# A fused decoder layer on one core: second half of the middle stages reordered, last norm and store on ScalarE

### Which function is being tuned?

```python
x = _layernorm(x + attn(x))                      # 16 heads, decay mask, group norm, silu gate
# state-space block, from ctx, gated by x
u = silu(conv4(in_proj @ ctx) + conv_b)
x_dbl = x_proj_w @ u                             # dt_lo (8 rows), B (16), C (16)
delta = softplus(dt_proj_w @ dt_lo + dt_proj_b)
state = state * exp(delta * A) + (delta * u) * B # over 256 tokens
y = (sum(state * C) + D * u) * silu(x)
x = _layernorm(x + y.T)
# experts
probs = softmax(x @ Wg.T); rw, sel = top_k(probs, 2); rw = rw / rw.sum()
for k in range(2):                               # e = sel[:, k], F = 896
    x1 = x @ W1.T + B1[e] (A1[e] x);  x3 = x @ W3.T + B3[e] (A3[e] x)
    h = silu(x1) * x3
    out += (h @ W2.T + B2[e] (A2[e] h)) * rw[:, k]
x = _layernorm(x + out)
```

### Which lines change?

On TensorE, `base` of step 12 is issued before the flip of x2, the logits of b before the low-rank product of nb, A1 in step 12, the routing rows and the step size within step 13, and A3 behind the spread rows; three `down` calls move. DBL and DT of nb go to bank 1. On VectorE the six conv operations move from step 9 to step 11 around the norm shift, `conv_gate` to between the two routing parts, `second_part` ahead of step 12's products, `step_sum` to the end of the stage. On ScalarE the tanh of step 11 comes before `normed`, the two copies of x2 directly behind it, and the softplus parts later. The third norm is applied by ScalarE (scale and bias, after a small shift on VectorE) in place of VectorE, and ScalarE issues every output transfer; before, SyncE issued the last one.

```diff
@@ -64,7 +64,7 @@
     th_ready=14, s_ready=14, q3_ready=14, xs_ready=7, xsum_ready=7, xs_used=14,
-    a2_ready=3, down_done=1, r3_ready=8, r3_pow=1, y_ready=2,
+    a2_ready=3, down_done=1, r3_ready=8, r3_pow=1, y_shift=1, y_ready=2,
 )
...
@@ -110,8 +110,8 @@
     _n = [_b + 1] if _b + 1 < B else []
-    STAGED += [("Z", _b)] + [("IN", n) for n in _n] + [("DBL", n) for n in _n] + [("X2", _b)] + [("DT", n) for n in _n]
-    STAGED += [(name, _b) for name in ("LG", "A1", "A3", "RT", "MK", "MD", "RW")]
+    STAGED += [("Z", _b)] + [("IN", n) for n in _n] + [("X2", _b), ("LG", _b)] + [("DBL", n) for n in _n] + [("A1", _b), ("RT", _b)]
+    STAGED += [("DT", n) for n in _n] + [(name, _b) for name in ("MK", "MD", "A3", "RW")]
 GEN = [(name, b) for name, b, _ in PRELUDE] + ROTATED + STAGED
...
@@ -128,7 +128,7 @@
 GEN_AT = [at for _, _, at in PRELUDE] + [bank_of(k, use) for k, use in enumerate(ROTATED)]
-GEN_AT += [{"X2": 1, "A1": 5, "A3": 1}.get(name, 0) for name, _ in STAGED]
+GEN_AT += [{"X2": 1, "DBL": 1, "DT": 1, "A1": 5, "A3": 1}.get(name, 0) for name, _ in STAGED]
 FILLED = {use: n + 1 for n, use in enumerate(GEN)}
...
@@ -162,7 +162,7 @@
 SUMS = [[], [0], [1], [2, 3], [4, 5], [6], [7, 8], [9, 10], [11, 12], [13, 14], [15], [], [], []]
-DOWNS = {10: (0, 1), 11: (2,), 12: (3, 4), 13: (5,)}
+DOWNS = {10: (0, 1), 12: (2, 3)}
 DOWNS_LAST = {4: (0,), 5: (1,), 8: (2,), 9: (3,), 12: (4,), 13: (5,)}
...
@@ -327,7 +327,7 @@
         r3 = keep
-        st3, ve3, mv3, rs3 = st1, ve1, mv1, rs1
+        st3, ve3, mv3, rs3, nm3 = st1, ve1, mv1, rs1, nm1
         yo = keep
...
@@ -467,11 +467,6 @@
                 sp.dma_start(ctx_sb[:], of(ctxT, b)).then_inc(sem["ctx_in"], 16)
-            def store(fb):
-                need(sp, "y_ready", fb, 2)
-                sp.dma_start(of(out, fb), yo[:]).then_inc(sem["y_out"], 16)
...
@@ -508,7 +503,6 @@
                 spread(b)
-            store(B - 1)
             need(sp, "y_out", B, 0)
...
@@ -987,10 +981,17 @@
+            def finished(fb):
+                need(act, "y_shift", fb, 1)
+                for t in range(NT):
+                    act.activation(yo[:, t], r3[:, t], ACT.Identity, bias=nm3[:, t:t + 1], scale=rs3[:, t:t + 1]
+                                   ).then_inc(sem["y_ready"], 1)
+                need(act, "y_ready", fb, 2)
+                act.dma_start(of(out, fb), yo[:]).then_inc(sem["y_out"], 16)
             def stage(b, fb, nb):
                 for n in range(len(MAIN)):
-                    if b is not None and n == 11:
-                        normed(b)
                     need(act, "xf_filled", fb, n + 1)
...
@@ -1006,33 +1007,32 @@
                     if n == 2 and fb > 0:
-                        need(act, "y_ready", fb - 1, 2)
-                        act.dma_start(of(out, fb - 1), yo[:]).then_inc(sem["y_out"], 16)
+                        finished(fb - 1)
                     if n == 4:
...
                         act.activation(keep[:], x2[:], ACT.Copy).then_inc(sem["keep_ready"], 1)
-                    if nb is not None:
-                        if n == 8:
-                            conv_input(nb)
-                        if n == 10:
-                            conv_tanh(nb)
-                        if n == 11:
-                            low_rank(nb)
-                    if b is not None and n == 12:
+                    if nb is not None and n == 8:
+                        conv_input(nb)
+                    if b is not None and n == 11:
+                        normed(b)
                         turned(b)
...
                     if nb is not None and n == 12:
-                        softplus_exp(nb)
-                    if b is not None and n == 13:
+                        conv_tanh(nb)
+                    if b is not None and n == 12:
                         weighed(b)
-                if nb is not None:
-                    softplus_log(nb)
+                    if nb is not None and n == 12:
+                        low_rank(nb)
                 if b is not None:
                     routed(b)
+                if nb is not None:
+                    softplus_exp(nb)
+                if b is not None:
                     spread(b)
...
                 if nb is not None:
+                    softplus_log(nb)
                     decays(nb, 0)
...
@@ -1041,6 +1041,8 @@
                     ratios(b)
+                if b is None:
+                    finished(fb)
...
@@ -1463,7 +1465,12 @@
                         shrink(fb, n - LAG)
-                    hidden(fb, n, n <= 1)
+                    hidden(fb, n, n <= 1 or n == 12 and b is not None)
+                    if n == len(MAIN) - 1 and b is not None:
+                        route_rows(b)
+                        if nb is not None:
+                            step_size(nb)
+                        down(fb, 4)
                     if n >= LAG:
...
@@ -1473,29 +1480,27 @@
                             token_z(b)
-                    if nb is not None:
-                        if n == 7:
-                            context(nb)
-                        if n == 11:
-                            low_rank(nb)
+                    if nb is not None and n == 7:
+                        context(nb)
                     if b is not None and n == 11:
+                        base(fb, 12)
                         flip_x2(b)
-                    if nb is not None and n == 12:
-                        step_size(nb)
                     if b is not None and n == 12:
                         logits(b)
+                        if nb is not None:
+                            low_rank(nb)
                     for m in sums.get(n, ()):
                         down(fb, m)
-                    if b is not None and n == 13:
+                    if b is not None and n == 12:
                         expert_inputs(b, "A1", A1)
-                        expert_inputs(b, "A3", A3)
                 if b is not None:
-                    route_rows(b)
+                    spread_rows(b, "MK", 0)
+                    down(fb, 5)
+                    spread_rows(b, "MD", 1)
+                    expert_inputs(b, "A3", A3)
                 shrink(fb, len(MAIN) - 1)
...
                     base(b, 1)
-                    spread_rows(b, "MK", 0)
-                    spread_rows(b, "MD", 1)
                 down(fb, FM - 1)
...
@@ -1526,12 +1531,14 @@
-            def conv(b):
+            def conv(b, i0=0, i1=2 * DC - 2):
...
                         i = 2 * k + j
+                        if not i0 <= i < i1:
+                            continue
                         if i >= 2:
...
@@ -1653,13 +1660,6 @@
                 dve.scalar_tensor_tensor(nm_[:], mv_[:, :, 0], -1.0, rs_[:], ALU.mult, ALU.mult).then_inc(sem[done], 1)
-            def norm_apply(b, src, mv_, rs_, dst, pow_, done):
-                need(dve, pow_, b, 1)
-                for t in range(NT):
-                    dve.tensor_scalar(dst[:, t], src[:, t], mv_[:, t, 0:1], rs_[:, t:t + 1], ALU.subtract, ALU.mult
-                                      ).then_inc(sem[done], 1)
...
@@ -1848,8 +1848,17 @@
                     units = SCANS[n] if b is not None else []
+                    if nb is not None and n == 11:
+                        conv(nb, 0, 2)
                     if b is not None and n == 11:
                         norm_shift(b, mv, rs, nm, "r2_pow", "r2_shift")
+                    if b is not None and n == 12:
+                        second_part(b)
+                    if b is not None and n == 13:
+                        route(b, 0)
+                        if nb is not None:
+                            conv_gate(nb)
+                        route(b, 1)
                     for i in units[:1]:
...
@@ -1875,26 +1884,18 @@
                     if n == 2 and fb > 0:
-                        norm_apply(fb - 1, r3, mv3, rs3, yo, "r3_pow", "y_ready")
+                        norm_shift(fb - 1, mv3, rs3, nm3, "r3_pow", "y_shift")
                     if n == 3 and b is not None:
                         z_gate(b)
-                    if n == 9 and nb is not None:
-                        conv(nb)
+                    if n == 11 and nb is not None:
+                        conv(nb, 2)
                     if n == 10 and b is not None:
...
                         norm_stats(b, r2, st, mv, ve, "r2_ready", 3)
-                    if n == 10 and nb is not None:
-                        conv_gate(nb)
-                    if n == 12 and b is not None:
-                        second_part(b)
-                        route(b, 0)
                     if n == 13:
                         second_input(fb, 0)
-                if b is not None:
-                    route(b, 1)
                 if nb is not None:
                     step_small(nb)
-                    step_sum(nb)
                 if b is not None:
...
@@ -1903,10 +1904,12 @@
                     masked_inputs(b, (2, 3))
+                    if nb is not None:
```

(3 more changed lines are left out.)

### Where does the old version spend its time?

How to read it: one execution, slowest core, us unless ns; L and a number is a source line. 1 busy time by engine, 2 the same in 40 slices (tenths; PEclk the granted TensorE clock), 3 DMA queues, 4 the chain that set the end, 5 groups by cost and what they waited for, 6 DMA issues and landing times.

```text
span 478.5 us, 7162 instructions
## 1 busy us (share of the span) xinstructions
PE 391.9 (82%) x2552; PEld 335.2 (70%) x2552; DVE 301.8 (63%) x643; ACT 189.8 (40%) x462; POOL 191.3 (40%) x207
## 2 busy tenths in 40 slices
PE   3776986878778557989798788979977899999993
PEld 2454765667556446889587778958776898789992
DVE  5546465675884619999236899942779993382224
ACT  3681557444424614453423635432264532131010
POOL 6015455246320454772214677131377632141221
PEclk9957899989859568999979899997989999999999
DMA  7640270000002101230300133020003300000000
GB/s 223 230 179 18 78 242 1 23 22 2 13 24 88 40 6 44 90 121 0 92 0 24 44 111 103 10 90 2 22 34 115 96 23 0 0 2 23 1 1 22
DMA packets 12339, 27.03 MB, mean 56 GB/s; under 512 B 1800, under 2 KB 3088, under 8 KB 12048
## 3 DMA queue, kind: packets, MB, share of 16 engines
q1 hardware_dynamic: 11440, 25.00, 15.8%
q10 hardware_dynamic: 864, 1.57, 1.0%
HBM read 25.39 MB, written 1.18 MB: 56 GB/s over the span
## 4 chain that ended last, share of the span: by engine, by line
PE 42%; DVE 30%; issue 14%; ACT 5%; POOL 5%; DMA 1%; SPq 1%; DVEq 0%; POOLq 0%; ACTq 0%
PE gen L1051 12%; PE xf L1051 11%; PE a2p L1051 9%; DVE ret L1597 6%; PE ret L1051 6%; DVE gen L1597 6%; DVE fth L1858 3%; PE acc L1051 3%; DVE ring L1605 2%; DVE sc L1614 2%; DVE ring L1671 2%; DVE cv L1537 2%; DMA wattn_sb<-in_wattn 1%; PE xf L1130 1%; POOL rs L598 1%
## 5 line engine op out<-in xcount | busy, mean ns | idle before, releaser
L1051 PE MATMUL xf<-am,wsplit 128*128 128x256 f32 x672 | 97.3, 296 | 0.1
L1051 PEld LDWEIGHTS xf<-am,wsplit 128*128 128x128 f32 x672 | 88.3, 197 | 2.2 <-DVE work L1869 0.5
L567 POOL TENSOR_TENSOR ring<-decay,brow 128x512 f32<-128x512 f32 x48 | 62.1, 1307 | 21.4 <-PE acc L1051 20.3
L672 POOL TENSOR_TENSOR work<-work,ratioT 128x256 f32<-128x256 f32 x28 | 20.6, 737 | 110.7 <-DVE work L1869 110.5
L1858 DVE SCALAR_TENSOR_TENSOR fth<-fth,xf 128x256 f32<-128x256 f32 x56 | 23.3, 415 | 62.2 <-ACT fth L998 62.1
L1051 PE MATMUL a2p<-work,wff_sb 128*128 128x256 f32 x224 | 60.1, 392 | 0.5 <-POOL work L672 0.5
L998 ACT ACTIVATE fth<-xf 128x256 f32<-128x256 f32 x56 | 20.9, 374 | 83.7 <-PE xf L1051 78.4
L1051 PE MATMUL xf<-x2s,wsplit 128*128 128x256 f32 x336 | 51.2, 303 | 0.4
L1051 PE MATMUL acc<-ident,ring 128*128 128x128 f32 x256 | 38.9, 281 | 12.8 <-DVE ring L1605 12.5
L1051 PEld LDWEIGHTS xf<-x2s,wsplit 128*128 128x128 f32 x336 | 45.4, 198 | 2.1 <-DVE work L1869 1.1
L1051 PEld LDWEIGHTS acc<-ident,ring 128*128 128x128 f32 x256 | 31.1, 145 | 18.6 <-DVE ring L1605 14.9
(11 more groups left out here) (278 smaller groups left out, 752.9 us busy)
## 6 DMA issues: line engine op xcount, KB each, us to landing
brow<-bc_dram SPq DMA_DIRECT2D x24, 256.0 KB, 3.6
crow<-bc_dram SPq DMA_DIRECT2D x24, 256.0 KB, 3.2
work<-in_wsp SPq DMA_DIRECT2D x3, 896.0 KB, 9.1
wff_sb<-in_wff SPq DMA_DIRECT2D x2, 896.0 KB, 7.7
am<-bc_dram SPq DMA_DIRECT2D x1, 1536.0 KB, 7.7
wattn_sb<-in_wattn SPq DMA_DIRECT2D x1, 1280.0 KB, 5.7
xT_sb<-in_xT SPq DMA_DIRECT2D x4, 256.0 KB, 2.7
wff_sb<-in_wff SPq DMA_DIRECT2D x3, 256.0 KB, 4.8
```

The costliest lines, as they stand in the source:

```text
L567: pool.tensor_tensor(ring[:, i % RING], du_of(b)[:, j].unsqueeze(1).broadcast_to([P, UN, S]), brow[:, c % 2], ALU.mult).then_inc(sem["driv ...
L672: pool.tensor_tensor(xs[:, n % 4], fq[:, m % 2], ratioT[:], ALU.mult).then_inc(sem["xs_ready"], 1)
L1051: return pe.matmul(o, l, r, skip_group_check=True, **kw)
```

### How long did it take before?

| what | value |
| --- | --- |
| time, median of 3 | 480.17 us (480.14 to 482.71) |
| profiled execution: its time, its span | 480.21 us, 478.5 us |
| PE busy (TensorE matmul) | 391.9 us, 82% |
| PEld busy (weight load) | 335.2 us, 70% |
| DVE busy (VectorE) | 301.8 us, 63% |
| ACT busy (ScalarE) | 189.8 us, 40% |
| POOL busy (GpSimd) | 191.3 us, 40% |
| granted TensorE clock, mean | 0.913 |
| chain that ended last, by engine | PE 42%, DVE 30%, issue 14%, ACT 5%, POOL 5% |

### Did it help?

New time over old: 0.9744, so faster.

The changed kernel takes 468.26 us (median, 467.27 to 469.74) against 480.15 us, medians that differ by 11.9 us. The ratio taken over all executions is 0.9744, 95% interval 0.9698 to 0.9789; taken of 480.2 us that is 12.3 us less, and the text goes by this figure. The profiled execution took 469.14 us, with a span of 467.4 us.

The account below looks back on a forecast made before the run. TensorE was taken to bound the kernel from a middle stage's last scan to the next stage's first; 11.4 + 1.3 + 2.0 - 0.7 = 14 us less gives 466 us, set at 467 for a possible lower clock; range 461 to 474 us.

Parts of the forecast that it names:

- TensorE bounds the second halves: Last scan of a middle stage to the next stage's first: TensorE sets the time; its stops, 3.6 us with b = 2, go.
- The stop brings the lower clock: Behind the 1.66 us stop for the softplus parts, b = 2: clock 0.50; removing 3.9 us of half clock was forecast.
- One new stop of 1.8 us: Low-rank waits for u behind the first routing part: about 1.0 us of small operations plus the gate's 0.69 us.
- 5.7 us were forecast for b = 1: Net gain per stage with b = 1 and 2: 3.6 us of stops and 3.9 of half clock, less the new stop.
- b = 2: 6.7 us forecast: Stage with b = 2: 5.7 us net from TensorE's stops and clock, about 1.0 us from the third norm leaving VectorE.
- b = 3: 2.3 forecast: Stage with b = 3, which has no preparation: 1.3 us, and about 1.0 us from the third norm leaving VectorE.
- The end: 0.7 forecast: Very end of the kernel: 0.7 us more for the hop to ScalarE.
- Norm off VectorE: Scan-bound half of two stages: VectorE's third norm, 1.15 us on the chain, leaves, for about 1.0 us each.
- The sum: 14 us forecast: Whole kernel: 11.4 us with b = 1 and 2, 1.3 with b = 3, 2.0 for the norm, less 0.7.
- The way to end slower: New stop before low-rank drops the clock; log, step sum and late A3 delay the next scan: 484 us.

### Why was the prediction right?

467 us was forecast and 468.26 us measured, against 480.15 us before. The mechanism was right as well: between the last scan of a middle stage and the first scan of the next, TensorE stops less, and its clock falls less. The main cause of the 12.3 us is there. From the residual (VectorE's first sum behind the scans) to the end sum (its last of the stage), TensorE's stops and the spell of half clock behind them shrank, and the three middle stages gave 2.9, 4.6 and 2.4 us; 4.0 us more came ahead of the residuals, mostly because the conv no longer stands before them. The largest single item is the stop ahead of the routing logits: with nothing but the logits' PSUM bank changed in the kernel before, this stop of 1.66 us went, the clock stayed full and the time fell by 10.0 us, to a ratio of 0.9792.

- **TensorE bounds the second halves: right from the flip of x2 on.** The forecast took every stop of TensorE there at its full length. Base of step 12 put back behind the flip in the changed kernel left a stop of about 1.1 us in each of three stages and cost 4.4 us: in the trace 3.4 us for the stops and 1.8 us for a lower clock with b = 2. Ahead of the flip the chain in the kernel before ran over VectorE's conv (1.66 us for five of its six operations) and the norm. With the conv put back there in the changed kernel, the residual came 1.6 and 1.7 us later and the kernel took 2.7 us more, a difference within the overlap of the two intervals.
- **The stop brings the lower clock: right, and it is the larger part.** The forecast had 1.9 us from eight down matmuls that took 3.76 us (1.97 us with the stop gone) and 2 us by estimate, 3.9 us together. The logits' bank alone gave 5.1 us in each stage (36.1 to 31.0 us from residual to end sum), 1.66 of stop and 3.4 of clock.
- **One new stop of 1.8 us, low-rank waiting for u behind the first routing part: right in size (1.91 us).** The sum took it at its own length and gave 466 us; one more us, to 467, stood for the lower clock that it might bring in some stage. It brought it with b = 1 (granted clock 0.63 behind it) and not with b = 2 (1.00), for 1.7 us. This is the largest error of a term: 5.7 us were forecast for b = 1, 4.5 us measured. With the conv gate ahead of the first routing part the stop fell to 0.42 us, the clock held, and the kernel took 464.24 us.
- **b = 2: 6.7 us forecast (5.7 and the norm's 1.0), 6.6 us measured.** b = 3: 2.3 forecast, 2.8 measured. The end: 0.7 forecast, 0.6 measured (6.16 to 6.72 us from the last end sum). That b = 2 fits so well is in part luck, for the same stop brought the lower clock one stage earlier.
- **Norm off VectorE, 1.0 us in each of two stages: right in the changed kernel, not in the kernel before.** With the norm put back on VectorE in the changed kernel, the trace has 0.8 and 1.2 us more ahead of the residuals of b = 2 and 3. With only the norm moved in the kernel before, the time fell by 1.7 us, but the trace has 0.7 us and nothing there, and 1.7 us from less half clock.
- **The sum: 14 us forecast, 13.3 us measured** in the two traces, over the stretches where the code differs; the start, with the same code, was 2.2 us longer in the trace after and is in no term.
- **The way to end slower, about 9 us per stage from the lower clock over 14 us of work, a late log and a late A3, did not happen.** The first scan of the next stage came 2.5 us behind the end sum, as before (2.56 us), and the lower clock came in one stage, for 1.7 us. The hand-over had room all the same: the step sum moved ahead and the Exp's table load moved into idle time gained 0.8 and 1.15 us per hand-over in the trace.

The new order and banks that took the logits' stop away in the change were not undone by themselves in the changed kernel; what this stop is worth is shown on the kernel before. Moving A3 behind the spread rows, and the order of the down calls, were not tried by themselves. The tanh of step 11 ahead of the norm, alone, gave a ratio of 1.0004.

### What carries over to other kernels?

Look at each stop of the bounding TensorE together with the granted clock behind it: 1.66 us of waiting cost 5.1 us here. Before reordering engines, ask what holds the stop; here it was a shared PSUM bank, and one word for another bank (ratio 0.9792) with one `base` call moved ahead (both: 0.9736) did as much as the whole reordering (0.9744). When small operations of one chain stand before an operation that TensorE waits for, try swapping them: that was another 5.5 us. And when a forecast of 1 or 2 us comes out, read in the trace whether its terms did: a spell of half clock is of the same size.

### What did the runs show of the hardware?

The same stop does not always bring the lower clock. In the changed kernel 1.91 us of waiting, between the same instructions, was followed by eight down matmuls of 3.46 us in the stage with b = 1 and of 1.99 us with b = 2; with only the hand-over edited it was 3.78 us with b = 2. With base of step 12 moved alone in the kernel before, 1.66 us of waiting was followed by 0.62 of the clock in one stage and 1.00 in the other. Over all traces of this case, 18 stages have a TensorE stop of 1.66 to 1.92 us between residual and end sum: in 16 of them the granted clock over this stretch was 0.90 to 0.95, in two it was 1.00. In the 21 stages whose stops there are at most 1.1 us it was 1.00 throughout. The Trainium skill, TensorE: Matmul & The Clock Gate, Part 1, says that the unit behind the clock watches activity in periods that run free of the kernel, so that the same code can meet it at another phase; the runs fit this and do not prove it. For a forecast it means that an edit which only shifts a stage in time can move that stage by 1.7 to 3.1 us (31.5 us from residual to end sum with b = 2 in the changed kernel, 33.2 with the norm put back on VectorE, 34.6 with the hand-over edited).

The part of the kernel that no edit touched, up to the first share (the routing share in step 1 of the first middle stage), ended anywhere between 188.1 and 191.0 us of the traces. The difference begins at eight matmuls of the attention's projections at 13 us. Before and after:

```profile
13.14 1.89 PE L1051 MATMUL a2p<-xT_sb,wattn_sb 128*128 128x256 f32 x8
13.22 2.84 PE L1053 MATMUL a2p<-xT_sb,wattn_sb 128*128 128x256 f32 x8
```

All thirteen traces fall into the same groups by this row. The four in which it took 1.89 us reach the first share at 188.1 to 188.4 us, the four with 2.12 to 2.26 us at 189.0 to 189.2, and the five with 2.81 to 3.10 us at 190.3 to 191.0. The granted clock was 1.00 in all of them at this place. So up to 1.2 us is lost at these matmuls; in the nine later traces another 0.5 to 1.4 us follows between 34 and 86 us. Why the matmuls take longer in some executions stays open.
